# Two or three buffers in turn for the sums of a batch's expert pairs

**Trace summary.** One profiled execution on the slowest core, in us unless ns is written; L12 is line 12 of the kernel. 1 busy time (PEld: TensorE's weight loads), 2 busy tenths in 40 slices (PEclk: granted clock), 3 DMA queues, 4 the chain that ended last, 5 costly groups with the idle time before them and its releaser, 6 DMA issues.

```text
span 677.5 us, 16170 instructions
## 1 busy us (share of the span) xinstructions
PE 631.5 (93%) x4643; PEld 322.6 (48%) x4643; DVE 547.7 (81%) x1271; ACT 426.1 (63%) x970; POOL 269.0 (40%) x403
## 2 busy tenths in 40 slices
PE   7899999999999999999999999999899989998980
PEld 5443333443434334343343434323258878887870
DVE  4896677779897997998899799798658757887874
ACT  2066676777676776777777667776834336675762
POOL 3313112333144335414533432440515416677774
PEclk9999899999999999999999999999989999999995
DMA  4567656444433423533333343340232033455432
GB/s 84 122 120 164 140 114 148 96 86 101 75 78 87 92 51 74 102 84 68 82 74 65 79 107 62 67 91 6 60 109 60 29 76 96 119 147 147 130 127 78
DMA packets 161969, 62.61 MB, mean 92 GB/s; under 512 B 110570, under 2 KB 155628, under 8 KB 161920
## 3 DMA queue, kind: packets, MB, share of 16 engines
q1 hardware_dynamic: 155008, 46.66, 32.3%
q0 software_dynamic: 5616, 13.26, 6.6%
q10 hardware_dynamic: 1296, 2.10, 0.8%
HBM read 37.97 MB, written 24.19 MB: 92 GB/s over the span
## 4 chain that ended last, share of the span: by engine, by line
PE 64%; DVE 11%; DMA 9%; issue 5%; SPq 5%; ACT 3%; POOL 3%; DVEq 0%; ACTq 0%; POOLq 0%
PE pvp L1053 14%; PE scoreB L1028 12%; PE scoreA L1014 11%; DVE mx L948 5%; DMA parts_dram<-parts 5%; PE scoreB L1643 4%; PE scoreA L1621 3%; PE scoreA L1623 2%; PE scoreA L1622 2%; DMA ks<-parts_dram 2%; ACT prob L921 2%; PE shared L536 2%; SPq L782 2%; PE shared L525 1%; PE shared L544 1%
## 5 line engine op out<-in xcount | busy, mean ns | idle before, releaser
L948 DVE TENSOR_REDUCE mx<-scoreA 128x2 f32<-128x1024 f32 x256 | 306.3, 1218 | 61.5 <-PE scoreA L1014 58.6
L921 ACT ACTIVATE prob<-scoreB 128x512 f32<-128x512 f32 x512 | 278.4, 599 | 120.2 <-PE scoreB L1028 119.8
L1014 PE MATMUL scoreA<-ks,qs 72*128 72x512 bf16 x512 | 193.9, 384 | 8.5 <-DMA ks<-parts_dram 5.8
L1028 PE MATMUL scoreB<-qs,ks 74*128 74x512 bf16 x512 | 194.9, 383 | 4.7 <-ACT prob L921 2.1
L1053 PE MATMUL pvp<-prob,v 128*32 128x512 f32 x1024 | 137.9, 611 | 0.8 <-ACT pv_sb L913 0.8
L1014 PEld LDWEIGHTS scoreA<-ks,qs 72*128 72x128 bf16 x512 | 49.4, 99 | 142.5 <-DVE mx L948 58.8
L1246 POOL DMA_INDIRECT y_dram<-prob x71 | 69.7, 982 | 44.0 <-issue 27.8
L1028 PEld LDWEIGHTS scoreB<-qs,ks 74*128 74x128 bf16 x512 | 49.3, 98 | 78.9 <-ACT prob L921 53.4
L499 POOL DMA_INDIRECT slots_dram<-rows,slot_i x64 | 63.3, 989 | 56.3 <-DMA ks<-parts_dram 31.2
L848 POOL CAST parts<-qk 128x256 bf16<-128x256 f32 x32 | 12.7, 398 | 177.1 <-ACT v_raw L574 165.8
L1503 ACT ACTIVATE prob<-scoreA 128x256 f32<-128x256 f32 x71 | 27.3, 384 | 27.1 <-PE shared L1631 14.0
(11 more groups left out here) (178 smaller groups left out, 920.8 us busy)
## 6 DMA issues: line engine op xcount, KB each, us to landing
qs<-parts_dram SPq DMA_DIRECT2D x96, 96.0 KB
parts_dram<-parts SPq DMA_DIRECT2D x32, 192.0 KB
slots_dram<-blank POOLq DMA_DIRECT2D x9, 520.0 KB, 7.2
prob<-slots_dram SPq DMA_DIRECT2D x71, 65.0 KB, 1.9
ks<-parts_dram SPq DMA_DIRECT2D x64, 64.0 KB
prob<-y_dram SPq DMA_DIRECT2D x7, 512.0 KB, 4.4
ks<-parts_dram SPq DMA_DIRECT2D x32, 96.0 KB
xin<-in_L_attn_x SPq DMA_DIRECT2D x32, 64.0 KB, 2.3
```

What stands on the lines that cost most here:

```text
L921: act.activation(prob[:, i % 2, j, 2 * u + c, :], scoreB[:, c], ACT.Exp, scale=SCALE).then_inc(exp_done, 1)
L948: dve.tensor_reduce(mx[:, i % 2, at // 2, at % 2 * 2:at % 2 * 2 + 2], scoreA[:, at % 2], AX.X, ALU.max).then_inc(max_done, 1)
L1014: ins = pe.matmul(scoreA[:, at % 2, c], qs[0:KR, st, j, qc * P:(qc + 1) * P], ks[0:KR, st, j, :], start=True, stop=True)
L1028: pe.matmul(scoreB[:, c], ks[0:KM, i, j, kc * P:(kc + 1) * P], qs[0:KM, i, j, :], start=True, stop=True).then_inc(b_ready, 1)
```

**Timings so far.**

| what | value |
|---|---|
| median of 3 runs | 676.91 us (676.42 to 678.59) |
| profiled execution, its time | 679.28 us |
| its span in the trace | 677.5 us |
| mean granted TensorE clock | 0.982 |
| TensorE busy | 631.5 us (93%) |
| VectorE busy | 547.7 us (81%) |
| ScalarE busy | 426.1 us (63%) |
| GpSimd busy | 269.0 us (40%) |

**Computes.**

```python
def moe(x):                                        # x: 8 x 512 x 128, after attention and layer norm
    gates = sigmoid(xf @ Wg)
    vals, idx = top_k(gates, 2)
    w = scatter(vals / vals.sum(-1))               # T x 8, two entries of each row not zero
    shared = silu(xf @ Ws1) * (xf @ Ws3) @ Ws2
    h = silu(einsum('td,edf->tef', xf, We1)) * einsum('td,edf->tef', xf, We3)
    routed = einsum('tef,efd,te->td', h, We2, w)
    return (shared + routed) / 3

x = layernorm(x + attention(x))
x = layernorm(x + moe(x))
```

**Change tried.** The buffer `z` has three parts in place of two, and batch `n` uses part `n % 3`; each part has a semaphore of its own for the store. A batch's first pair addition thus waits for the store of three batches before, not of two. The pair buffers `yb` stay two.

```diff
-        z = early[:, TILES * D + 2 * 4 * TOP_K * D:][:, 0:2 * 4 * D].rearrange("p (b c d) -> p b c d", b=2, c=4)
+        z = early[:, TILES * D + 2 * 4 * TOP_K * D:][:, 0:3 * 4 * D].rearrange("p (b c d) -> p b c d", b=3, c=4)
...
-        out_stored = [sem(f"out_stored{r}") for r in range(2)]
+        out_stored = [sem(f"out_stored{r}") for r in range(3)]
...
-            sp.wait_ge(out_stored[0], 16 * (B // 2))
-            sp.wait_ge(out_stored[1], 16 * (B // 2 + 1))
+            for r in range(3):
+                sp.wait_ge(out_stored[r], 16 * (len(range(r, B, 3)) + ((B - 1) % 3 == r)))
...
                 if c == 0:
                     need(dve, yb_loaded[slot], 16 * (uses + 1))
-                    need(dve, out_stored[slot], 16 * uses)
+                    need(dve, out_stored[n % 3], 16 * (n // 3))
                 pairs = yb[:, slot]
-                dve.tensor_tensor(z[:, slot, c], pairs[:, c, 0, :], pairs[:, c, 1, :], ALU.add).then_inc(pair_done, 1)
+                dve.tensor_tensor(z[:, n % 3, c], pairs[:, c, 0, :], pairs[:, c, 1, :], ALU.add).then_inc(pair_done, 1)
...
-                to = z[:, batch.slot, c]
+                to = z[:, n % 3, c]
...
-                dve.bn_stats(fst[:, c, :], z[:, batch.slot, c, :]).then_inc(fstats_done, 1)
+                dve.bn_stats(fst[:, c, :], z[:, batch.n % 3, c, :]).then_inc(fstats_done, 1)
...
-                at = z[:, batch.slot, c, :]
+                at = z[:, batch.n % 3, c, :]
...
-                              z[:, batch.slot].rearrange("p c d -> p (c d)")).then_inc(out_stored[batch.slot], 16)
+                              z[:, batch.n % 3].rearrange("p c d -> p (c d)")).then_inc(out_stored[batch.n % 3], 16)
...
-                              z[:, last.slot, 2 * h:2 * h + 2].rearrange("p c d -> p (c d)")) \
-                   .then_inc(out_stored[last.slot], 16)
+                              z[:, last.n % 3, 2 * h:2 * h + 2].rearrange("p c d -> p (c d)")) \
+                   .then_inc(out_stored[last.n % 3], 16)
```

**Predicted.** It took TensorE to pace the blocks, stopped by VectorE's waits for the store, and GpSimd's scatters to set the end. Gains of 2.1 us among the blocks and 1.0 us at the end, 3.1 us, gave 673.8 us (671.6 to 675.8).

**Outcome.** Run time went down by 0.56%.

The kernel with three buffers took 674.01 us (median of 20 runs), against 678.24 us for the kernel before in as many runs beside it: a ratio of 0.9944 with a 95% interval of 0.9924 to 0.9964, so 0.56% faster (0.36% to 0.76%). Single executions of either kernel scatter over some 6 to 9 us. Part of that arises ahead of the change: the first pair addition of batch 0 came between 581.7 and 585.1 us in the six profiled executions of this study. It took 92.43 us before (677.5 - 585.07) and 88.84 us after (673.4 - 584.56): 3.59 us shorter.

A forecast was written before the change was run, and what follows sets the result against it.

The forecast's parts named there:

- all six waits: VectorE's first pair addition of a batch waits for ScalarE's store of `z`, six times, 12.0 us; the change removes these.
- the condition that remains: At a batch's first pair addition, the load of the pairs still holds VectorE; half of 4.3 us taken as returned.
- strongest way to the other side: Loads of pairs come later as scatters fall behind, stalls only change name, time stays at 676 us; no change 0.28.
- the four waits among the blocks: VectorE's waits for the store among the blocks, together 5.6 us, estimated to cost TensorE about 4.3 us.
- The half: Among the blocks, half of TensorE's 4.3 us taken as returned, 2.1 us.
- GpSimd's queue of scatters: In the drain after the blocks, this queue sets the end; one more wait, 2.44 us, falls there.
- its outer case: If the loads of pairs never hold, the whole 4.3 us and the end's gain give about 671.6 us.
- the first stall: VectorE's first wait, 2.32 us: only about 1.0 us returned, as the 4.7 us load lands near 610.35 us.
- feared for later groups: In later groups, less stalling leaves GpSimd less time to catch up, and the load is issued behind its scatters.
- the end would gain 1.0 us: At the end, the last batch can start near 668.5 instead of 669.53 us, about 1.0 us.

**Why the prediction was right.**

The prediction said 673.8 us, between 671.6 and 675.8 us, and faster; 674.01 us were measured, 0.56% less than before. That the two times lie so near is luck: the forecast gain of 3.1 us was taken from 676.91 us, the median of three runs, and the kernel before took 678.24 us in the twenty runs beside the kernel after, so the times fell by 4.2 us (2.4 to 5.2 us by the interval). The stage, from VectorE's first pair addition to the end of the span, fell by 3.59 us in the traces. The main cause of the gain is that VectorE's first addition of a batch no longer waits for the store that ScalarE issued two rounds earlier. With the third buffer kept and only that wait put back, the six waits returned with 11.4 us, and the stage took 91.88 us, against 92.43 us before the change and 88.84 us with it.

- It said that the change removes the store from all six waits, 12.0 us in all, and adds no work. That was right: the trace after has no wait for a store there, and the engines' busy times are those of before within 0.7 us.
- It said that the load of the pairs is the condition that remains and withholds part of the gain. That was right: after the change VectorE waits five times, 8.5 us in all, for that load. With the load issued a round sooner as well, the four additions among the blocks did not wait at all. Its strongest way to the other side, that the stalls only change their name, came true in part: 2.89 of the 5.5 us among the blocks stayed, with the load in the store's place.
- It said that the four waits among the blocks cost TensorE 4.3 us, of which half would come back. The cost was well sized: with none of the four waits left, the way from the first pair addition to ScalarE's store at the end of group 8, the last group of blocks, took 67.78 us, against 72.06 us before, 4.28 us. Of this 2.35 us came back (69.71 us after), where 2.1 us were forecast. The half was a guess and not worked out wait by wait: the first, second and fourth wait fell by 1.45, 1.14 and 0.66 us and the third grew by 0.59 us, so that their sum comes to about half is luck.
- It named GpSimd's queue of scatters as what sets the end, but carried TensorE's whole gain to the end all the same. The last scatter came only 1.87 us sooner in the stage. Near the end GpSimd's scatters follow each other at about 1.28 us each, and the last one started 5.25 us behind TensorE's last group of matmuls before and 5.73 us after. When all of the blocks' stalls were taken away, 4.28 us, it started 6.42 us behind, and came 3.11 us sooner in the stage (77.78 to 74.67 us). So its outer case, 671.6 us if the loads never hold, left this limit out: the 4.3 us do not all reach the end.
- It said 1.0 us of the first stall would return, because the load of 4.7 us would land near 610.35 us. This step missed: VectorE's wait fell from 2.32 to 0.87 us and TensorE's from 1.76 to 0.30 us, 1.46 us. The load, issued at 605.12 us, let the addition start at 609.44 us, so it took 4.3 us at most; taking the 4.7 us of one load as fixed was the error. The third wait went the other way, from 1.03 to 1.62 us, as the prediction had feared for later groups: its load was issued 3.69 us before VectorE was ready for it, against 4.73 us before the change, and let the addition start 5.3 us after its issue, against 4.6 us to landing before.
- It said that the end would gain 1.0 us, the last batch's additions starting near 668.5 us. This term was mis-sized: 1.72 us were measured from the last scatter to the end. Its own numbers give less, 665.6 + 3.1 = 668.7 us and so 0.8 us. It went by the later of the last two loads, issued at 665.6 us and 3.1 us long, but the first addition waits for the earlier one, issued about 0.4 us sooner, at 665.18 us. With only the last batch's wait for the store put back, that part took 14.48 us, against 12.93 us with the change and 14.65 us before, so it is a gain of its own, beside that among the blocks.

The sum of the two parts, 1.87 + 1.72 = 3.59 us, is near the 3.1 us of the prediction, with one part smaller and the other larger than forecast; that the two misses partly cancel is luck too.

**What to carry to other kernels.**

A buffer that is filled, normalized in place and stored can be worth a third copy when its store is issued only a round or two before the engine comes back to it: here each return waited 0.7 to 4.0 us for it. The gain is not the wait that goes but the distance to the next condition of the same instruction, so look that one up first; here the load of the pairs kept 2.89 of the 5.5 us among the blocks. Look also at what makes the wait long: with two buffers and that load issued a round sooner, the last scatter came as early in the stage (75.88 us) as with three buffers (75.91 us), though nothing was gained behind it. And follow the gain to the end of the kernel: what TensorE won among the blocks reached the end only as far as GpSimd's scatters kept up.

**What the hardware showed that was not expected.**

A store of 256 KB landed in 2.2 us when it was issued 3.44 us after a load of 512 KB and in 4.8 us when it was issued 0.83 us after one, though the two are issued by different engines. The distance is not all that counts: with the waits for the store put back in the kernel with three buffers, stores issued 1.42 and 1.43 us after a load landed in 3.2 and 4.4 us. The Trainium skill, "DMA: Bandwidth & Descriptors", section "Queues, rings and completion order", says that SyncE's and ScalarE's DMA queues are rings on the same 16 DMA engines, not engines of their own; by that rule the two transfers share them, and the trace agrees with its 4.8 and 2.2 us.

The issue of one load of pairs took SyncE 1.31 us, where the others took 0.43 us at the median, and its addition was the one that waited longer than before. That load, before and then after:

```profile
631.14 0.44 SPq L1270 DMA_DIRECT2D prob<-y_dram  x1
```

```profile
629.05 1.31 SPq L1270 DMA_DIRECT2D prob<-y_dram  x1
```

The same load took 1.57 us to issue with all waits for the store put back and 1.38 us with the last one put back, but 0.45 us when issued a round sooner, with three buffers and with two. What holds it is open; no run isolated it.
